# A graph network kernel: the distance table moves from GpSimd to ScalarE, two counts and one wait change places

**Trace summary.** How to read it: one execution, slowest core, us unless ns; L and a number is a source line. 1 busy time by engine, 2 the same in 40 slices (tenths; PEclk the granted TensorE clock), 3 DMA queues, 4 the chain that set the end, 5 groups by cost and what they waited for, 6 DMA issues and landing times. The chain is left out here.

```text
span 1616.0 us, 43438 instructions
## 1 busy us (share of the span) xinstructions
PE 1273.5 (79%) x7809; PEld 993.3 (61%) x7809; DVE 961.2 (59%) x3966; ACT 942.8 (58%) x2137; POOL 581.6 (36%) x685
## 2 busy tenths in 40 slices
PE   2889899984999858984599994696579997679636
PEld 2644444443777647983477773596467775579524
DVE  8799899970666545553356665553436666455334
ACT  1577777772666447772466653675346664577501
POOL 7365556101222244334212333533312223442322
PEclk9899999996999989995599997998569999899855
DMA  2036776765566343226456643532745552442265
GB/s 70 7 104 167 190 194 161 199 187 186 178 200 200 109 120 103 85 65 138 93 183 203 205 149 96 163 85 73 151 126 184 203 206 102 131 125 77 59 135 108
DMA packets 142379, 222.96 MB, mean 138 GB/s; under 512 B 32391, under 2 KB 110239, under 8 KB 142280
## 3 DMA queue, kind: packets, MB, share of 16 engines
q1 hardware_dynamic: 110872, 167.02, 35.3%
q0 software_dynamic: 31408, 54.84, 12.1%
HBM read 130.48 MB, written 96.12 MB: 140 GB/s over the span
## 5 line engine op out<-in xcount | busy, mean ns | idle before, releaser
L1759 PE MATMUL bank<-h_parts,shared 128*128 128x512 f32 x1875 | 484.7, 407 | 29.3 <-ACT shared L1370 29.3
L1759 PEld LDWEIGHTS bank<-h_parts,shared 128*128 128x128 f32 x1875 | 341.3, 191 | 92.5 <-issue 29.5
L1343 POOL DMA_INDIRECT token_results<-at_in_sb,dest x192 | 187.6, 977 | 285.4 <-ACT at_in_sb L1448 251.5
L1316 POOL DMA_INDIRECT slot_inputs<-phase_buffer,slot_now x150 | 147.2, 981 | 382.0 <-DVEq L1592 259.6
L1370 ACT ACTIVATE shared<-at_in_sb 128x640 fp32r<-128x640 f16 x375 | 242.6, 725 | 5.4 <-POOLq L947 3.1
L606 DVE TENSOR_SCALAR oh_m<-iota_m,key_m 128x400 f16<-128x400 f16 x980 | 234.8, 317 | 1.6 <-issue 1.2
L704 PE MATMUL bank<-oh_m,oh_s 128*128 128x400 f16 x980 | 197.1, 332 | 22.8 <-DVE oh_m L606 10.1
L140 PE MATMUL bank<-identf,h_new 128*128 128x128 f32 x200 | 62.2, 411 | 121.7 <-DVE h_new L990 112.3
L704 PEld LDWEIGHTS bank<-oh_m,oh_s 128*128 128x128 f16 x980 | 84.6, 96 | 114.4 <-issue 67.1
L492 ACT ACTIVATE oh_s<-bank 128x512 f16<-128x512 f32 x250 | 144.0, 599 | 0.8 <-PE bank L718 0.3
L479 ACT ACTIVATE piece<-bank 128x400 f16<-128x400 f32 x196 | 99.2, 506 | 64.8 <-PE bank L704 48.5
(11 more groups left out here) (198 smaller groups left out, 2467.6 us busy)
## 6 DMA issues: line engine op xcount, KB each, us to landing
at_in_sb<-at_scratch SPq DMA_DIRECT2D x75, 800.0 KB, 5.0
slot_inputs<-fill SPq DMA_DIRECT2D x24, 1161.0 KB, 9.1
phase_buffer<-slot_inputs SPq DMA_DIRECT2D x96, 258.0 KB, 2.9
at_scratch<-piece SPq DMA_DIRECT2D x25, 800.0 KB, 3.9
stage<-in_pieces SPq DMA_DIRECT2D x60, 256.0 KB
phase_buffer<-token_results SPq DMA_DIRECT2D x48, 128.0 KB, 2.4
phase_buffer<-token_results POOLq DMA_DIRECT2D x48, 128.0 KB, 3.6
token_results<-at_in_sb,dest POOLq DMA_INDIRECT x192
```

The lines of the kernel that those rows point to most:

```text
L1316: nc.gpsimd.indirect_dma_start(out=slot_x[:], out_offset=bass.IndirectOffsetOnAxis(ap=slot_now[:, v % 2, k:k + 1], axis=0), in_=agg_out[:, ...
L1343: nc.gpsimd.indirect_dma_start(out=results[:], out_offset=bass.IndirectOffsetOnAxis(ap=dest[:, q, s:s + 1], axis=0), in_=y_sb[:, q, s], in ...
L1759: last = nc.tensor.matmul(bank[u][:, 0:2 * H], at_r[:, slot, s, :], h_parts[:, s].rearrange("p k f -> p (k f)"), start=(a + s == 0), stop= ...
```

**Starting point.**

- median of three runs: 1625.0 us
- profiled execution: 1617.62 us, span 1616.0 us
- busy over the span: TensorE 79%, VectorE 59%, ScalarE 58%, GpSimd 36%
- granted TensorE clock, 22 to 39, 39 to 60, 60 to 80, 80 to 362 us: 0.89, 0.76, 0.83, 1.00
- TensorE idle behind `h_new` until 39.77 us: 8.52 us
- TensorE idle before the turned keys, until 65.84 us: 4.84 us
- window products begin: 79.89 us
- 80 to 362 us: VectorE, TensorE, ScalarE busy: 256.2, 253.6, 215.0 us
- last store of a slab issued, next block's first work: 361.33 us, 372.15 us
- ScalarE's table load before its first conversion at 378.96 us: 1.28 us

**Reference program.**

```python
h = relu(layernorm(x)) @ W_in + b_in
for l in range(3):
    agg = segment_sum(h[src], dst, N) / deg
    logits = concat([h, agg]) @ router_W[l] + router_b[l]
    gates = softmax(top_k(logits, 2))
    moe = sum of gates * expert_e(agg)      # 4 experts with one matrix, 4 with two
    h = h + sigmoid(h @ conf_W[l] + conf_b[l]) * moe
return x + h @ W_out + b_out
```

**Patch.** The pass that writes `near` on GpSimd is replaced by 40 activations on ScalarE, three to a block from block 2 of the projection on, each a copy of `coef` scaled by one column of `own`. GpSimd computes `coef` first and does the memsets and counts that stood before it after it, `gidx` last of them. `KEYS_AT` goes from 18 to 16. `fill` and `s_cleared` live for the whole program, SyncE no longer waits for the clears at the end of the first block, and GpSimd waits for them before the first scatter of each layer. ScalarE computes one exponential as it enters the second part.

```diff
--- before.py
+++ after.py
@@ -98,9 +98,11 @@
         slow_flag = sb("slow_flag", [1, 1], I32)
         h_new = sb("h_new", [P, 2, H], F32)
         hT = sb("hT", [P, 2, KH, P], F32)
+        fill = sb("fill", [P, WIDE], F32)
         bank = [ctx.enter_context(nc.psum_tensor(f"bank{i}", [P, 512], F32)) for i in range(8)]
 
         held = sem("held")
+        s_cleared = sem("s_cleared")
 
         def hold(eng, s, value):
             eng.wait_ge(s, value)
@@ -209,18 +211,19 @@
             oh_s = sb1("oh_s", [P, 2, BC, P], F16)
             oh_m = sb1("oh_m", [P, HOTS, CH, MW], F16)
             piece = sb1("piece", [P, 2, NB, P], F16)
-            fill = sb1("fill", [P, WIDE], F32)
             junk = sb1("junk", [P, ROWLEN], F32)
 
             s_const = sem("s_const")
             s_zero = sem("s_zero")
-            s_cleared = sem("s_cleared")
             s_wait = sem("s_wait")
             s_last = sem("s_last")
             XC = 4
             PARTS = [(c * (NB - 1) // XC, (c + 1) * (NB - 1) // XC) for c in range(XC)]
             assert (NB - 1) % XC == 0
-            KEYS_AT = 18
+            KEYS_AT = 16
+            NEAR_AT = 2
+            PER = 3
+            NEARS = -(-GP * CH // PER)
             x_in = [sem(f"x_in{c}") for c in range(XC + 1)]
             s_early = sem("s_early")
             var_ready = sem("var_ready")
@@ -239,6 +242,8 @@
             ed_in = [sem("ed_in0"), sem("ed_in1")]
             ed_in_soft = [sem("ed_in_soft0"), sem("ed_in_soft1")]
             s_near = sem("s_near")
+            s_coef = sem("s_coef")
+            s_tables = sem("s_tables")
             kk_ready = sem("kk_ready")
             kT_done = sem("kT_done")
             kT_ready = sem("kT_ready")
@@ -337,7 +342,6 @@
                 store(NB - 1, 0)
                 for slot in range(2):
                     sp.wait_ge(at_stored[slot], 16 * (BODIES + 2 - slot))
-                sp.wait_ge(s_cleared, 2 * BODIES * 16)
 
             @block.gpsimd
             def _(pool):
@@ -374,12 +378,6 @@
 
                 nc.gpsimd.memset(fill[:], 1e6)
                 pool.drain().then_inc(s_zero, 1)
-                nc.gpsimd.memset(vtotal[:], 0.0)
-                nc.gpsimd.memset(key_k[:], 0.0)
-                nc.gpsimd.memset(keyT[:], 1.0)
-                counted((iota_m, [[1, MW]], 1, 0), (gidx, [[1, GROUPS], [0, CH]], 0, 0), (expert_no, [[1, NE]], 0, 0),
-                        (region_0, [[REGION, NE]], 0, 0))
-
                 for t in range(3):
                     nc.gpsimd.tensor_scalar(since[:, t:t + 1], iota_p[:], float(BC * (t + 1)), None, ALU.is_ge)
                     nc.gpsimd.affine_select(out=own[:], in_=own[:], compare_op=ALU.not_equal, fill=1.0,
@@ -408,10 +406,13 @@
                 nc.gpsimd.tensor_tensor(coef[:], coef[:], j_lo[:], ALU.add)
                 pool.drain()
                 nc.gpsimd.tensor_tensor(coef[:], coef[:], j_one[:], ALU.add)
-                pool.drain()
-                nc.gpsimd.tensor_tensor(near[:], own[:].unsqueeze(2).to_broadcast([P, BC, P]),
-                                        coef[:].unsqueeze(1).to_broadcast([P, BC, P]), ALU.mult)
-                pool.drain().then_inc(s_near, 1)
+                pool.drain().then_inc(s_coef, 1)
+                nc.gpsimd.memset(vtotal[:], 0.0)
+                nc.gpsimd.memset(key_k[:], 0.0)
+                nc.gpsimd.memset(keyT[:], 1.0)
+                counted((iota_m, [[1, MW]], 1, 0), (expert_no, [[1, NE]], 0, 0), (region_0, [[REGION, NE]], 0, 0),
+                        (gidx, [[1, GROUPS], [0, CH]], 0, 0))
+                pool.drain().then_inc(s_tables, 1)
 
                 def src_keys(par, n):
 
@@ -492,6 +493,12 @@
                     nc.scalar.activation(oh_s[:, half, GRP * g:GRP * (g + 1)].rearrange("p c n -> p (c n)"),
                                          bank[6 + g % 2][:], ACT.Relu).then_inc(hot_s_ready, 1)
 
+                def near_of(chunks):
+
+                    for c in chunks:
+                        last = nc.scalar.activation(near[:, c], coef[:], ACT.Copy, scale=own[:, c:c + 1])
+                    last.then_inc(s_near, 1)
+
                 for b in range(NB + 3):
                     if b < NB:
                         relu(b)
@@ -499,7 +506,12 @@
                         keep_transpose(act, b - 2, b % 2, bank[1][:, 0:H])
                     if b >= 3:
                         keep_logits(act, b - 3, b - 3, 0)
+                    if NEAR_AT <= b < NEAR_AT + NEARS:
+                        if b == NEAR_AT:
+                            act.wait_ge(s_coef, 1)
+                        near_of(range(PER * (b - NEAR_AT), min(BC, PER * (b - NEAR_AT + 1))))
                     if b == KEYS_AT:
+                        act.wait_ge(s_tables, 1)
                         for k in range(2):
                             keep_keys(k, k, bank[5][0:3 * BC, k * P:(k + 1) * P], 2)
                     if KEYS_AT < b <= KEYS_AT + NGRP:
@@ -646,7 +658,7 @@
                         normalise(b + AHEAD)
                     first_state(b)
                     if b == KEYS_AT - 2:
-                        dve.wait_ge(s_near, 1)
+                        dve.wait_ge(s_tables, 1)
                         edges_in(0, GBODY // 2, GBODY // 2)
                         keys(0, 0, SLOTS)
                 turn(0, 0, first=True)
@@ -750,7 +762,8 @@
                     if b >= 3:
                         logits_of_block(pe, b - 3, (b - 3) % 2, 0, bank[4][:, 0:NE1], 2)
                     if b == KEYS_AT:
-                        pe.wait_ge(s_near, 1)
+                        pe.wait_ge(s_tables, 1)
+                        pe.wait_ge(s_near, NEARS)
                         for half in range(2):
                             turn_keys(half, 0, 3, bank[5][0:3 * BC, half * P:(half + 1) * P])
                     if KEYS_AT < b <= KEYS_AT + NGRP:
@@ -1320,6 +1333,7 @@
                         hold(pool, scattered, 32 * (n + 1))
                         pool.sem_inc(agg_free, 1)
 
+                    pool.wait_ge(s_cleared, 2 * TRIPS * 16)
                     scatter(0, 0)
                     with pool.Fori(0, (NB - 1) // AGG) as i:
                         for k in range(AGG):
@@ -1352,6 +1366,7 @@
             def _(act):
                 slow = act.value_load(slow_flag[0:1, 0:1], min_val=0, max_val=1)
                 act.sem_inc(aT_ready, 2)
+                nc.scalar.activation(ex[:], rdeg[:, 0:2], ACT.Exp)
                 act.sem_inc(hi_ready, KF)
                 act.sem_inc(y_final, 8)
                 for u in range(2):
```

**Forecast.** The prediction saw no engine full in the first 80 us and the 282 us window stage bound by VectorE, only moving earlier. Its terms, -9.4 - 1.3 = -10.7 us, gave 1614.5 us, 8 times in 10 between 1606 and 1622.

**Outcome.** The kernel needs nearly the same time, 0.37% less.

The kernel after takes 1616.63 us (median of 20 runs, 1612.95 to 1620.01); the kernel before, run beside it, 1623.93 us (20 runs, 1616.45 to 1631.31). The ratio is 0.9963, interval 0.9951 to 0.9974: 6.0 us less, between 4.2 and 8.0 (the ratio applied to 1623.93). The two medians alone lie 7.3 us apart, inside that interval; this document goes by the ratio throughout. The profiled execution after took 1615.73 us, with a span of 1614.1 us.

What follows compares the result with a forecast made beforehand.

Steps and rivals of the forecast that it cites:

- GpSimd's first fetch near 32 us, the last near 51, the keys near 55: Projection: without the pass over `near`, GpSimd fetches from near 32 us, not 40.60; fetches end near 51, key work near 55.
- TensorE's wait for the keys stays: Projection: TensorE's 4.84 us wait for the turned keys was to remain, now caused by GpSimd's fetches.
- The windows at 70.5 us, 9.4 us earlier: End of the projection: window products were to start near 70.5 us instead of 79.9, a gain of 9.4 us.
- 3 us for two more blocks: Projection behind the keys: twelve blocks instead of ten would be left, costing about 3 us more.
- The count of `gidx` gives 3.5 us back at the cast and takes them from the projection: Cast L554, 4.08 us beside that count, regains about 3.5 us; the moved count then holds VectorE inside the projection, cancelling it.
- ScalarE's 40 passes over the table at 0.22 us each: Projection: 0.65 us a block against some 0.5 us of slack, costing up to 2 us, mostly hidden by the key wait.
- Leaving out SyncE's wait for the clears gives nothing: End of the first block: zero gain, as the last store of `at_scratch` ends 1.5 us later and must still be awaited.
- The early exponential takes the 1.28 us table load out of the chain: Before the first conversion: ScalarE's table load leaves the chain, counted as 1.3 us gained.
- The total, 1614.5 us: Whole kernel: 10.7 us saved, giving 1614.5 us, against three runs that spread over 14 us.

**Why the prediction was nearly right, and what it missed.**

The main cause of the 6.0 us (ratio 0.9963, interval 0.9951 to 0.9974; the medians, 1623.93 and 1616.63 us, lie 7.3 apart): the keys of the first slab, which TensorE waits for in the middle of the projection, are ready 10.7 us earlier (65.84 to 55.11 us). They need both GpSimd, done with its sixteen edge fetches, and VectorE, arrived at the block where it makes the keys. Without the 8.74 us pass over `near` GpSimd's fetches end at 50.5 instead of 58.8 us; without its stall beside that pass, with the projection started 3.7 us earlier and the keys taken two blocks sooner, VectorE is there at 50.8 instead of 61.7. Two blocks more then follow the keys, so that 6.6 us reach the window stage. That the early fetches are needed is shown by runs: with the first fetch alone held back to 40 us the ratio was 0.9999 (0.9981 to 1.0016) and the windows began at 79.73 us, and with the keys also put back to block 18 it was 1.0009 (0.9989 to 1.0029). That VectorE must come early too is read from traces: before, it was the later of the two (61.7 against 58.8 us); with the table alone moved to ScalarE the fetches ended at 50.7 us, VectorE came at 59.8, and the windows began only at 78.71. Run times do not show it: that kernel's ratio was 0.9979 (0.9961 to 0.9997), which overlaps the whole change.

- GpSimd's first fetch near 32 us, the last near 51, the keys near 55: right (32.30, 50.5, 55.11). TensorE's wait for the keys stays: right, 4.84 us in both, whereas the 8.5 us idle behind `h_new` disappeared. The prediction named GpSimd's fetches as what holds the keys; before the change it was VectorE, 3 us behind them, and after it both came within 0.3 us. So there is luck in the 55 us: VectorE was in time because TensorE, at half clock (1.2 GHz, granted 0.50) from about 27 us on, was back at the full 2.4 GHz from 41.2. In an execution that had the early exponential and the move of the clears' wait undone, and the same projection, it was back at 43.4 us, and VectorE came 1.2 us behind the fetches; in two kernels where TensorE stayed at half clock up to the key wait, both with the keys at block 18 (one with the first fetch held back, one with the table alone moved), VectorE came at 59 to 60 us.
- The windows at 70.5 us, 9.4 us earlier: the step that failed; measured 73.33, 6.6 earlier. Its own terms, 10.8 us at the keys less 3 us for two more blocks, give only 7.8; the sum was written 1.6 us too high. And the two blocks cost 4.2 us, not 3 (18.22 us from keys to windows against 14.05; 17.22 in the kernel with only the wait for the clears and the exponential put back): behind the key wait TensorE ran at half clock for 6.6 us, where it had been 3.7, at 2.6 us a block instead of 1.34, and waited 0.75 us for ScalarE's last logits before the first window where it had waited 0.26.
- The count of `gidx` gives 3.5 us back at the cast and takes them from the projection: right in sizes. The cast fell from 4.08 to 0.59 us, TensorE's first transpose from 22.15 to 18.46 us, and a cast of `h_parts` beside the moved count rose from 0.29 to 2.79. That the two cancel is nearly what the traces show, as far as they can. Take two kernels in which TensorE ran at half clock all the way to the key wait, both with the keys at block 18: with the counts moved behind `coef` (and the fetches held back) VectorE came to the keys at 58.99 us, with the counts ahead of it and the table alone moved at 59.80, 0.8 us later. The latter had part of the gain already, as `gidx` came last of its counts: the cast took 0.68 us and the first transpose came at 20.28. A third kernel with the counts moved got there at 55.99 us, but its half clock had ended at 47.6.
- ScalarE's 40 passes over the table at 0.22 us each: mis-sized, 0.39 us for one and 0.29 for each behind it. More important, ScalarE waits 2.58 us for `coef` inside the projection; TensorE idles 2.26 us behind it and then runs at half clock. The key wait hides it in the kernel after.
- Leaving out SyncE's wait for the clears gives nothing: right. With the wait put back (and the exponential gone) the next block began 10.7 us after the last store was issued; in the four kernels without the wait it was 10.5 to 11.2. The store queued behind the last clear lands 1.2 to 1.5 us after it.
- The early exponential takes the 1.28 us table load out of the chain: right, 1.1 to 1.2 us.
- The total, 1614.5 us, with a saving of 10.7 from 1625.0 (which gives 1614.3): 2.1 us below the measured median, but the saving was 6.0 us, and the forecast of it 4.7 too large. Part of the nearness is luck: the base of three runs was 1.1 us above the median of twenty, and the two medians lie 1.3 us further apart than the ratio says. The range of 1606 to 1622 held it. At the first conversion of the layers the profiled execution was 7.6 us ahead; the runs confirm 4.2 to 8.0 us of it at the end.

The Trainium skill, page "SBUF — State Buffer", section "Who interferes with whom", says that GpSimd and VectorE share one pair of ports as an exclusive lock: whichever issues first holds it for the whole instruction, against casts in a two-port mode and against operations with two inputs in SBUF while GpSimd reads. The trace agrees: a two-input subtraction took 8.88 us beside the 8.74 us pass, and casts took 4.08 and 2.79 us beside the 3.84 us count. With the table alone moved and `gidx` last of the counts, the same cast began at 15.25 us, ahead of the count at 15.62, and took 0.68.

The Trainium skill, page "ScalarE: Activation LUTs", section "What ACT_TABLE_LOAD costs", gives 280 ns + 0.833 ns an element for an activation with one per-partition operand, and about 93 ns of overlap back to back: for 128 elements an estimate of 387 and 294 ns. The trace agrees, 390 and 290 ns.

**What to carry to other kernels.**

A wait that needs two engines is shortened only by moving the later one, and moving one makes the other the later: list the arrival of both at the meeting point before adding up gains. A stall ahead of such a wait costs less than its length, and so does its removal; what counts is the time at which the wait ends, plus the work that stands behind it. Where the clock of an engine can stay low for longer or shorter, places in one trace can be off by more than the effect sought: here the low level ended anywhere from 40.5 to 60 us in five traces of the same stretch of work. Only the run times say what holds for most executions. Before moving work to a seemingly idle engine, see when its input is ready: an in-order engine that waits for it holds up everything else it does.

**What the runs showed of the hardware that was not expected.**

An idle time of 2 to 3 us of TensorE in the projection was followed by the lower clock level (1.2 GHz, granted 0.50) for very unlike lengths of time, with TensorE nearly always busy behind it. The kernel after and four of the others give TensorE the same work until it comes to the keys. The low level lasted until 41.2 us in the kernel after (idle 2.26 us), 40.5 with the fetches held back (idle 1.99), 43.4 with only the clears' wait and the exponential put back as before (idle 2.82), 47.6 with the keys at block 18 (idle 2.45), and up to the wait for the keys at 60 us with the fetches held back and the keys at block 18 (idle 2.95). With the table alone moved (idle 3.01 us) it also lasted up to that wait. A block took 2.24 us at that level and 1.48 at 2.4 GHz, so twelve blocks at the lower level cost 9 us, as much as the stall that was removed. The edits do not explain the lengths: the kernel with only the clears' wait and the exponential put back differs from the kernel after in nothing that runs before 340 us. What decides the length stays open: each of these kernels was profiled once, and no run took the idle time away.
